# Four waves: the convolution's output stage on VectorE alone, head units two ticks sooner, logits first in a tick

**Profile.** The page is one execution under the profiler, slowest core; times in us unless marked ns, Lnnn a source line. Parts: engine busy times, 40 slices in busy tenths (PEclk is TensorE's granted clock), DMA queues, the critical chain, the costliest instruction groups (busy, mean ns, idle before and its releaser), DMA issues.

```text
span 1016.5 us, 18474 instructions
## 1 busy us (share of the span) xinstructions
PE 914.8 (90%) x5433; PEld 774.1 (76%) x5433; DVE 760.0 (75%) x2716; ACT 764.8 (75%) x1525; POOL 611.8 (60%) x560
## 2 busy tenths in 40 slices
PE   4767999999999899999889998669999999999997
PEld 3656888878888778888678787558787777777897
DVE  3554788779777977987687667368887878888885
ACT  1356778868888678887666674478988898898996
POOL 2144454555555555656544455278887888888896
PEclk9669999999999999999999999679999999999999
DMA  6000000111011011000000001000000010000000
GB/s 176 23 1 21 22 2 21 32 32 33 2 32 32 1 32 32 21 3 11 11 22 13 3 27 39 1 12 24 25 26 26 27 43 24 24 25 26 26 25 22
DMA packets 48136, 25.34 MB, mean 25 GB/s; under 512 B 2851, under 2 KB 47606, under 8 KB 48038
## 3 DMA queue, kind: packets, MB, share of 16 engines
q1 hardware_dynamic: 46768, 23.44, 8.1%
q10 hardware_dynamic: 1078, 0.53, 0.2%
q0 software_dynamic: 192, 0.20, 0.1%
HBM read 18.92 MB, written 4.19 MB: 23 GB/s over the span
## 4 chain that ended last, share of the span: by engine, by line
PE 30%; POOL 21%; DVE 18%; issue 13%; ACT 10%; DVEq 0%; ACTq 0%; POOLq 0%
POOL gates L524 8%; POOL conv L517 5%; PE ps L1318 5%; PE ps L1320 5%; PE ps L1319 4%; POOL first L517 4%; PE ps L1365 3%; DVE gates L754 3%; PE ps L1434 2%; POOL gates L507 2%; PE ps L1394 2%; DVE splits L731 2%; DVE gates L757 1%; PE ps L1354 1%; ACT gates L1050 1%
## 5 line engine op out<-in xcount | busy, mean ns | idle before, releaser
L504 POOL TENSOR_TENSOR gates<-h_state,gates 128x512 f32<-128x512 f32 x80 | 103.0, 1287 | 243.8 <-ACT gates L1050 243.8
L1318 PE MATMUL ps<-splits,gru_w 128*128 128x512 f32 x480 | 197.8, 412 | 1.3 <-DVE splits L719 1.1
L1320 PE MATMUL ps<-splits,gru_w 128*128 128x512 f32 x480 | 190.5, 397 | 0.0
L1319 PE MATMUL ps<-splits,gru_w 128*128 128x512 f32 x480 | 190.5, 397 | 0.0
L524 POOL TENSOR_TENSOR gates<-h_state,small 128x512 f32<-128x512 f32 x128 | 135.0, 1055 | 10.9 <-DVE small L800 10.9
L795 DVE TENSOR_REDUCE small<-h_state 128x4 f32<-128x512 f32 x128 | 86.9, 679 | 43.5 <-ACT h_state L1093 43.1
L507 POOL TENSOR_TENSOR gates<-gates 128x512 f32<-128x512 f32 x80 | 108.7, 1358 | 15.0 <-ACT gates L1053 9.7
L1320 PEld LDWEIGHTS ps<-splits,gru_w 128*128 128x128 f32 x480 | 90.8, 189 | 22.3
L1318 PEld LDWEIGHTS ps<-splits,gru_w 128*128 128x128 f32 x480 | 90.9, 189 | 20.7 <-DVE splits L719 1.3
L1319 PEld LDWEIGHTS ps<-splits,gru_w 128*128 128x128 f32 x480 | 91.2, 190 | 18.7
L1043 ACT ACTIVATE gates<-ps,gate_b 128x512 f32<-128x512 f32 x80 | 55.4, 693 | 57.2 <-PE ps L1320 57.1
(11 more groups left out here) (220 smaller groups left out, 2458.4 us busy)
## 6 DMA issues: line engine op xcount, KB each, us to landing
gates<-in_adj SPq DMA_DIRECT2D x19, 256.0 KB, 2.9
x_all<-in_x SPq DMA_DIRECT2D x16, 256.0 KB, 3.6
out_x<-x_all SPq DMA_DIRECT2D x16, 256.0 KB, 2.7
first<-in_adj SPq DMA_DIRECT2D x13, 256.0 KB, 3.0
conv<-in_adj SPq DMA_DIRECT2D x12, 256.0 KB, 3.3
splits<-splits SPq DMA_DIRECT2D x128, 4.0 KB
edges<-in_adj SPq DMA_DIRECT2D x4, 256.0 KB, 3.2
he_first<-in_L_gnn_fp_w ACTq DMA_DIRECT2D x1, 512.0 KB, 8.6
```

Source lines behind the costliest of these rows:

```text
L504: pool.tensor_tensor(flat(diff[:, b]), h_of(g), flat(cand_n[:, b]), ALU.subtract).then_inc(c_d, 1)
L1318: pe.matmul(ps[:, bank], hi, hi_s, start=start, stop=False)
L1319: pe.matmul(ps[:, bank], lo, hi_s, start=False, stop=False)
L1320: return pe.matmul(ps[:, bank], hi, lo_s, start=False, stop=stop)
```

**Old kernel.**

| | before |
|---|---|
| median of 3 runs, us | 1015.41 (1015.2 to 1018.18) |
| profiled execution, us | 1018.38 |
| its span in the profile, us | 1016.5 |
| busy: PE, DVE, ACT, POOL | 914.8 (90%), 760.0 (75%), 764.8 (75%), 611.8 (60%) |
| PE busy share, 560 to 620 us | 97% |
| PE busy share, 640 to 680 us | 59% |
| ACT and POOL busy share, 900 to 1000 us | 92% and 87% |
| granted TensorE clock at 600:620, 620:640, 640:660, 660:680, 680:700 | 1.00, 0.79, 0.67, 0.68, 1.00 |
| scale of the output, ACT L1067 | x64, 18.2 us |
| bias of the output, POOL L512 | x16, 20.7 us |
| ReLU and residual, DVE L781 | x16, 11.7 us |

**Computes.**

```python
h = relu(layernorm(x)); x = x + _L0_gnn_ref(h, adj, ...)      # one attention layer
h = relu(layernorm(x)); x = x + _L1_gnn_ref(h, adj, mask, ...) # 5 steps of a gated recurrent cell
h = relu(layernorm(x)); x = x + _L2_gnn_ref(h, adj, W, b)      # the convolution
h = relu(layernorm(x)); x = x + _L3_gnn_ref(h, adj, ...)      # 8 attention heads

def _L2_gnn_ref(X, adj, W, b):
    adj_hat = adj + eye(N)
    d = sum(adj_hat, -1) ** -0.5
    H = (d[:, None] * adj_hat * d[None, :]) @ X
    return relu(einsum('bnf,of->bno', H, W) + b)

def _L3_gnn_ref(feats, adj_mat, ...):
    # per head: logits = q + k.T, -1e9 where there is no edge, leaky_relu, softmax,
    # attn @ feat_proj; then one projection, bias, residual, sigmoid
```

**Patch.** The output stage of the convolution, three operations on three engines (scale on ScalarE from PSUM, bias on GpSimd, ReLU and residual on VectorE a tick later), becomes one function on VectorE, in the tick in which the scale was for late groups and one tick later than the scale for the others. `UNIT_0` moves from tick 82 to tick 80 with all that counts from it. TensorE issues the logits of a unit at the head of its tick, ahead of the convolution's matmuls, except for unit 0. The heads' normalization of group 2 moves from tick 80 to tick 74 and joins the list of the first two. Unit 3 waits for the last aggregate of the convolution, whose buffer it overwrites.

```diff
...
 C_TICKS = NG * STEPS
 FIRST_TICK = -10
 LATE = 12
-UNIT_0 = C_TICKS + 2
+UNIT_0 = C_TICKS
 LAST_TICK = UNIT_0 + UNITS + HEADS
 VALUES_0 = C_TICKS - 5
 
...
 
 def heads_ln_at(t, offset):
 
-    for k, at in enumerate((62, 68)):
+    for k, at in enumerate((62, 68, 74)):
         if t == at + offset:
             return k
     return None
...
 
         d_ld = sem("d_adj_landed")
         d_pow, d_dscale, d_T, d_adjT = sem("d_pow"), sem("d_scale"), sem("d_transposed"), sem("d_adjT")
-        d_HT, d_HTk, d_o, d_t, d_t1, d_x3 = (sem("d_HT"), sem("d_HT_kept"), sem("d_out"), sem("d_scaled"),
-                                             sem("d_biased"), sem("d_x3"))
+        d_HT, d_HTk, d_o, d_t, d_x3 = (sem("d_HT"), sem("d_HT_kept"), sem("d_out"), sem("d_biased"), sem("d_x3"))
 
         e_ld = [sem(f"e_adj_landed{i}") for i in range(2)]
         e_M, e_T, e_hi, e_lo = sem("e_mask_values"), sem("e_h_transposed"), sem("e_hT_high"), sem("e_hT_low")
...
                 pool.wait_ge(c_sz, t + 1)
                 pool.tensor_tensor(diff[:, b], diff[:, b], gate_z[:, b], ALU.mult).then_inc(c_zd, 1)
 
-            def add_b2(g):
-
-                pool.wait_ge(d_t, g + 1)
-                pool.tensor_tensor(d_ts, d_ts, bcast(b2row[:, :]), ALU.add).then_inc(d_t1, 1)
-
             def shift(u):
 
                 pool.wait_ge(u_Y, u + 1)
...
                 k = conv_at(t, 1, 1)
                 if k is not None:
                     ln_pow(ln_d, k)
-                k = conv_at(t, 5, 4)
-                if k is not None:
-                    add_b2(k)
                 k = heads_ln_at(t, 1)
                 if k is not None:
                     ln_pow(ln_e, k)
-                if t == C_TICKS + 1:
-                    ln_pow(ln_e, 2)
                 if step_at(t):
                     h_minus_n(t)
                 if t == 70:
...
                 back(dve, d_HT, g)
                 dve.tensor_tensor(d_adjTs, by_graph(ps[:, conv_banks(g)[0]]), bcast(ident[:, :]), ALU.add).then_inc(d_adjT, 1)
 
-            def relu_add(g):
-
-                dve.wait_ge(d_t1, g + 1)
+            def conv_out(g):
+
+                dve.wait_ge(d_o, g + 1)
+                for j in range(GW):
+                    last = dve.scalar_tensor_tensor(d_ts[:, j], ps[:, conv_banks(g)[2], j * P:(j + 1) * P],
+                                                    deg[:, g, j:j + 1], b2row[:, :], ALU.mult, ALU.add)
+                last.then_inc(d_t, 1)
+                dve.wait_ge(d_t, g + 1)
                 dve.scalar_tensor_tensor(x_all[:, g], d_ts, 0.0, x_all[:, g], ALU.max, ALU.add).then_inc(d_x3, 1)
 
             def constant_rows():
...
                     dve.wait_ge(e_M, g + 1)
                 dve.wait_ge(u_S, u + 1)
                 back(dve, u_E, u - 3)
+                if u == 3:
+                    dve.wait_ge(d_HT, NG)
                 for j in range(GW):
                     last = dve.tensor_tensor_reduce(X_of(u)[:, j], ps[:, q, j * P:(j + 1) * P], M_s(g)[:, j], 1.0,
                                                     -3.0e38, ALU.add, ALU.max, max_of(u)[:, j:j + 1])
...
                 k = conv_at(t, 2, 2)
                 if k is not None:
                     ln_shift_scaled(k)
-                k = conv_at(t, 6, 5)
-                if k is not None:
-                    relu_add(k)
+                k = conv_at(t, 5, 4)
+                if k is not None:
+                    conv_out(k)
                 k = conv_at(t, None, 2)
                 if k is not None:
                     add_self(k)
...
                     ln_stats(ln_e, k, d_x3, k + 1)
                 if t == 64:
                     constant_rows()
-                if t == C_TICKS:
-                    ln_stats(ln_e, 2, d_x3, 3)
-                if t == C_TICKS + 2:
-                    ln_shift(ln_e, 2)
                 if t >= UNIT_0:
                     heads_tick(t - UNIT_0)
 
...
                 act.wait_ge(d_HT, g + 1)
                 back(act, d_o, g)
                 act.activation(flat(d_HTs), ps[:, conv_banks(g)[1]], ACT.Copy).then_inc(d_HTk, 1)
-
-            def scale_o(g):
-
-                act.wait_ge(d_o, g + 1)
-                back(act, d_x3, g)
-                for j in range(GW):
-                    last = act.activation(d_ts[:, j], ps[:, conv_banks(g)[2], j * P:(j + 1) * P], ACT.Copy,
-                                          scale=deg[:, g, j:j + 1])
-                last.then_inc(d_t, 1)
 
             def heads_apply(g, graphs):
                 b = g % 2
...
                     high_hT((66, 72).index(t))
                 if 0 < t - VALUES_0 <= HEADS:
                     keep_V(0, t - VALUES_0 - 1)
-                k = conv_at(t, None, 4)
-                if k is not None:
-                    scale_o(k)
                 if step_at(t - 3):
                     high_g(t - 3)
                 if step_at(t - 2):
...
                     conv_apply(k)
                 if step_at(t):
                     candidate_and_update(t)
-                k = conv_at(t, 4, None)
-                if k is not None:
-                    scale_o(k)
                 k = first_at(t, 7)
                 if k is not None and k < WAVE:
                     first_high(k)
                 if step_at(t - 1):
                     high_h(t - 1)
                 k = heads_ln_at(t, 2)
-                if k is not None:
+                if k is not None and k < 2:
                     heads_apply(k, range(GW))
                 if t == C_TICKS + 2:
                     heads_apply(2, range(GW))
...
 
             def heads_tick(t):
                 g, h = divmod(t, HEADS)
-                if 0 <= t < UNITS:
-                    logits(t)
                 if h == 3 and 1 <= g < NG - 1:
                     keys_and_queries(g + 1)
                 if 0 <= t - 5 < UNITS:
...
                     transpose_he(g + 2)
 
             for t in range(FIRST_TICK, LAST_TICK):
+                if 0 < t - UNIT_0 < UNITS:
+                    logits(t - UNIT_0)
                 if step_at(t):
                     gate_products(t)
                 k = conv_at(t, 4, 3)
...
                     keys_and_queries((67, 73).index(t))
                 if 0 <= t - VALUES_0 < HEADS:
                     values(0, t - VALUES_0)
+                if t == UNIT_0:
+                    logits(0)
                 if t >= UNIT_0:
                     heads_tick(t - UNIT_0)
 
```

**Predicted.** TensorE was to bound the gated ticks, ScalarE and GpSimd the heads, and a chain across engines the convolution between. Savings of 10.5 and 5.5 us less 3 us made 13 us, with zero for the gated ticks: 1002.5 us, range 995 to 1010.

**After the run.** The kernel now needs 1.5% more time.

The changed kernel takes 1031.21 us (median of 4 runs, 1026.1 to 1037.67) against 1016.33 us of the kernel before (4 runs, 1015.2 to 1018.18): ratio 1.0148, 95% interval 1.0085 to 1.0211. It is 1.5% slower. Its profiled execution took 1037.67 us, the slowest of the four, with a span of 1035.9 us. So the two spans lie 19.4 us apart, and the medians 14.9 us.

What follows compares the result with a forecast made beforehand.

Steps and rivals of the forecast that it cites:

- the twelve groups' output in the gated ticks: Gated ticks: four added VectorE operations out of PSUM, about 1.4 us a group before the candidate, counted as zero cost.
- The way named for slower: Gated ticks: VectorE's longer stage, 1.4 + 0.7 us, delays TensorE in twelve groups, 25 us, giving 1027 us; slower 0.06.
- The gain between the layers: Between gated cell and heads: shorter convolution rounds and earlier units, less what is given back, together save 13 us.
- Three rounds of the convolution of the last four groups: Between gated cell and heads: cutting the chain shortens each round from 9.1 to 5.5 us, saving about 10.5 us.
- The two units that pass inside the rounds: Heads' units during the last four groups' convolution: two more pass there at 2.76 us each, saving 5.5 us.
- what ScalarE and VectorE give back: Same rounds: group 2's normalization and first exponentials share ScalarE's ticks, VectorE carries the output; 3 us taken off.

**Why the prediction was wrong.**

It forecast 1002.5 us, and 1031.2 was measured.

**The main cause.** The convolution's projection writes PSUM bank 6, and in the ticks of groups 0 to 7 the same bank is wanted a little later, in the same tick of TensorE, by the transposes of the first layer of a later group. In the tick of group 11 a matmul of the heads' values wants it. Before the change ScalarE's scale read the bank in the tick of the projection and released it. Now VectorE's output stage does, at the head of its next tick and behind the new state, which waits for GpSimd. TensorE stood before those transposes for 24.9 us in 8 places, against 3.3 us in 2 places before, and before the values for 3.6 us against 0.9. The same matmuls took 11.1 us longer, at the lower clock that followed six of the nine stalls and one pair of shorter gaps. The gated ticks went from 546.0 to 578.8 us. With the stage moved back into the projection's tick, same engine, same work, the wait before the transposes was 1.8 us, TensorE's busy time was back from 530.2 to 521.3 us (519.1 before the change), the gated ticks took 546.6 us and the kernel 1000.71 us. With VectorE's stage for groups 0 to 11 as the only change to the kernel before, it took 1042.64 us against 1015.57.

**The step that failed.** The prediction said of the twelve groups' output in the gated ticks: "TensorE is the limit there and VectorE has slack, so I count zero". The premise was right and the conclusion did not follow. It weighed busy time, which VectorE had to spare: with the bank released by ScalarE and just as many operations at the same place on VectorE the kernel took 1003.6 us. It did not ask who waits for the semaphore that the moved operation raises. The source answers it without a run: `conv_project` claims bank 6 until `d_t`, the next claim of bank 6 in TensorE's order is `second_h`, and `d_t` had gone from the tick of the projection, on ScalarE, to the tick behind it, on VectorE. The count is in the source as well: projections of the first eight groups fall on ticks 26, 31, ... 61, and these are ticks of `second_h`, every fifth from 6 to 61. The last four of the twelve fall behind its end, on ticks 66, 70, 74 and 78, and of these the last meets `values` in its tick, which claims bank 6 there. The trace of before gave a hint in a small wait of 3.3 us for this release, in two of the eight places: there it was already the last thing to come. At one of them the release came 2.9 us later after the change, and the wait grew from 2.46 to 5.34 us.

**The way named for slower.** It was 25 us, VectorE's stage ahead of the candidate in twelve groups, and 1027 us. The gated ticks lost 32.8 us and the kernel took 1031.2, so the time is near, but by luck; the mechanism is not the one named. Nine groups paid, not twelve, and they paid for a bank that was held and not for VectorE's time as such.

**The gain between the layers.** 13 us were forecast, and the stretch from the last new state to the last logits went from 370.6 to 357.7 us, 12.9 us; with the new stage for the last four groups, the earlier units and the logits' place, but the first twelve groups as before, the kernel took 1002.75 us, 12.8 us less than the 1015.57 of before. The terms were less exact than the sum. Three rounds of the convolution of the last four groups were to shrink by 10.5 us (three times 3.6 is 10.8), from 9.1 to 5.5 us each; measured from the first keep to the fourth they took 17.1 us, 5.7 us each, but those before had taken 25.3, 8.4 on average, and so 8.2 us were saved. The 9.1 us came from one round, the longest of the three. The two units that pass inside the rounds, less what ScalarE and VectorE give back, were to bring 2.5 us; what is left for them and the clock is 12.9 - 8.2 = 4.7 us. TensorE's busy time in this stretch fell by as much, from 335.3 to 330.6 us at a granted clock of 0.99 instead of 0.95, a gain for which the prediction had no term. That the sum came to 12.9 is in part luck.

**The clock.** The prediction had no term for it. After a stall of 5.3 us TensorE worked 4.8 us at a granted clock of 0.51, its level of 1.2 GHz: 512-column matmuls began 0.43 us apart instead of 0.235. The Trainium skill, "TensorE: Matmul & The Clock Gate", Part 1, gives these as the idle and the busy level of the clock, and says that the level is set by how busy TensorE has been recently. By that rule a stall can cost more than its length, and the trace agrees: 21.7 us of added idle time went with 11.1 us of added busy time for an unchanged number of matmuls. It did not do so each time; behind three of the nine stalls the clock stayed at 1.00.

The whole bank, and not its bytes, is what the kernel's claims go by. The Trainium skill, "PSUM — Partial Sum Buffer", in the section "PSUM bank collisions raise a hardware error", has a rule that asks for this: guard PSUM with semaphores by bank and quadrant, or simply by bank, and not by address. No run here tried another way.

**What to carry to other kernels.**

When an operation moves to another engine or tick, follow every semaphore that it raises to who waits for it, above all the release of a PSUM bank or a buffer, and look at what stands ahead of the operation in the new engine's program order; idle time on that engine is no help if it lies before an instruction that is waiting itself. A small wait in the profile for that very release is a warning, because in that place the release already comes last; where there is none, as in six of the nine places here, a later release can still use up the slack. Where others want the bank soon, place the operation that drains PSUM directly behind its producer, in the same tick, and let what does not hold the bank come later: here that turned 1031 us into 1001 us with no work removed.

**What was unexpected.**

The clock answered equal gaps differently. Six of the nine stalls after the change were 2.70 us long, in front of the same instruction; behind three of them the granted clock fell, and behind three it did not. One of them ended at 335.3 us and the granted clock stayed at 1.00:

```profile
332.60:335.30 2.70, 0.01 (x1) 0.02 (x1) 2.43 (x7) 0.69 (x2) 0.58 (x1) 1.00 0.00 0
335.30:340.00 4.70, 4.69 (x27) 4.05 (x28) 1.51 (x3) 1.73 (x4) 0.00 (x0) 1.00 0.00 0
```

Another ended at 414.1 us, and the clock fell after it:

```profile
411.40:414.10 2.70, 0.04 (x1) 0.08 (x2) 2.48 (x7) 0.64 (x2) 0.54 (x1) 1.00 0.00 0
414.10:417.00 2.90, 2.90 (x16) 2.61 (x17) 0.54 (x1) 0.00 (x0) 0.00 (x0) 0.72 0.00 0
417.00:420.00 3.00, 3.00 (x10) 2.31 (x10) 0.66 (x1) 1.76 (x4) 0.00 (x0) 0.70 0.00 0
```

The four executions of the changed kernel lay 11.6 us apart, with mean granted clocks between 0.962 in the slowest and 0.974 in the fastest, where those of the kernel before lay 3.0 us apart. That the stalls make this spread is not shown: the kernel that has VectorE's stage for groups 0 to 11 as its only change has the same stalls, and its four executions lay 5.4 us apart, where those of the kernel before beside it lay 5.2 us apart.
